# Decoder kernel on one core: the norm behind the second self-attention done batch by batch inside its loop, and the values' bias carried into the projection's bias

## The chip, the core and the metric

The kernel runs on one core of a Trainium2 chip. The metric is the device time in microseconds (us) of one execution. The kernel before has a median of 1484.53 us over 3 runs (1480.54 to 1486.04). TensorE (PE) multiplies and transposes into eight banks of PSUM; VectorE (DVE), ScalarE (ACT) and GpSimd (POOL) compute element by element, SyncE (SP) issues most transfers. Each engine works its own instructions in the order in which they are written, and semaphores are the only ties between them.

## The reference

x has 16 batches of 100 rows and 256 columns. It runs through six steps, each `x = x + f(layernorm(x))`: a gated recurrent attention, a cross-attention over 361 context rows with 16 heads, a product with quantised weights, a causal self-attention with 16 heads of 16 columns and a bias by distance, a cross-attention with one head and a mask, and a quantised feed-forward part. The change concerns the fourth step and the norm ahead of the fifth:

```python
qkv = x @ W_attn.T + b_attn
q, k, v = jnp.split(qkv, 3, axis=-1)
...
att = jax.nn.softmax(att, axis=-1)
y = jnp.einsum('bhqk,bhkd->bhqd', att, v)
y = y.transpose(0, 2, 1, 3).reshape(B, T, C)
y = y @ W_proj.T + b_proj
...
x = x + _L1_attn_ref(_layernorm(x, axis=-1), ...)
x = x + _L1_xattn_ref(_layernorm(x, axis=-1), ctx_1024, ctx_1024, ..., mask_BxS2_ik1)
```

The weights of a softmax row add up to one, so a bias on v comes out of the attention as that bias, and through the projection as `b_v @ W_proj.T`, the same for all rows.

## The kernel before

The program is written out engine by engine by hand; no scheduler or planner moves anything. Four stages matter.

Layer 0's cross-attention runs over 16 batches with 8 pairs of heads each (`in_pairs`; `pe_pair`, `act_pair`, `dve_pair` hold what each engine does for one pair). In the first batch TensorE also multiplies the distance bias with a mirror matrix, one fourth in each of the pairs 0 to 3 (`mirrored`, L985), and ScalarE copies it back (L1592). In a pair TensorE makes scores (L936), keys of the next batch (L745 to L747), transposes of the probabilities of the pair before (L944), values and the weighted sum (L952); VectorE takes the maxima (L2176), ScalarE the exponents (L1576) and later the copy pT (L1568, L1570).

The self-attention of layer 1 is the loop `for b in range(B)` that each engine has. For batch b TensorE makes the scores of b+1 (`head_scores`, L1150), transposes the exponents of b in four parts (`heads_transposed`, L1168), puts the output product of b-1 between them (`heads_output`, L1200), projects keys or queries for a later pair of batches (`keys_projected` L1109, `queries_projected` L1123; up to b = 12), weights the values (`heads_weighted`, L1186, into `Y_BANK`) and projects the values of b+2 (`values_projected`, L1136). VectorE scales the weighted heads of b-1 (`heads_scaled`: reciprocal L2276, product L2279), copies the values of b+1 with their bias (`values_out`, L2240), adds the distance bias to the scores of b+1 and takes their maxima (`biased` L2248, `highest` L2254), with `outputs_added` (L2285, x of b-1) between them, and takes statistics (L2290). GpSimd subtracts the maxima (L696), ScalarE makes the exponents (L1665) and copies the transposed parts (L1672).

Behind the loop stands the norm of all 16 batches: `norm(2)` on VectorE (aggregates L1822, reciprocal L1825, normalised rows `z` L1829), `all_transposes(2)` on TensorE (L738) and `all_copies` on ScalarE (L1401), which fill `zT`.

The last cross-attention runs in slots, one for each batch, four to a group (`in_slots`, `pe_slot` and so on). The first slot of a group multiplies the group's part of `zT` with `wqk` (L1268). SyncE fetches the feed-forward part's parked weights once x of the last batch is there (L579 to L582), and GpSimd splits them (L705, L707). In each slot VectorE scales the scores by the mask and adds its other form (L2323, L2325), takes the maximum (L2326), copies a transposed context part (L2330) and makes the masks of the next batch (L2346, L2347).

## Time and profile before

| | |
|---|---|
| median of 3 runs | 1484.53 us (1480.54 to 1486.04) |
| the profiled execution | 1487.75 us |
| its span | 1486.0 us |
| PE busy | 1283.6 us (86%) |
| DVE busy | 1038.8 us (70%) |
| ACT busy | 739.6 us (50%) |
| POOL busy | 252.7 us (17%) |
| mean granted TensorE clock | 0.935 |

The span is what the trace covers; the execution is 1.75 us longer than it. Busy shares are averages over stages with different limits, so the change is judged from the stretches that it touches. The granted clock is a share of TensorE's full speed.

### The profile page before, as it was taken

Reading aid. Unit: us, or ns where it says so; the run is one execution under the profiler, and the core shown is the slowest. Engines: PE = TensorE matmul, PEld = TensorE weight load, DVE = VectorE, ACT = ScalarE, POOL = GpSimd, SP = SyncE. Lnnn points to the kernel's source line nnn. Section 1 sums busy time; section 2 is a strip of 40 time slices with the busy share of each in tenths; the row PEclk is TensorE's granted clock in tenths of the full one; section 3 lists DMA queues with packets and bytes.
Section 4 is the critical chain, followed back from the end, with each engine's and each line's share of the span. In section 5 each row is a group of like instructions: output and inputs, shape, how many; then the busy total and the mean of one; then the engine's idle time right before and its main releaser. Section 6 shows DMA issues by size and latency. Waiting matters only on the chain.

```text
span 1486.0 us, 27736 instructions
## 1 busy us (share of the span) xinstructions
PE 1283.6 (86%) x9826; PEld 1092.9 (74%) x9826; DVE 1038.8 (70%) x2584; ACT 739.6 (50%) x1807; POOL 252.7 (17%) x312
## 2 busy tenths in 40 slices
PE   4889799896899999999999999999879978969319
PEld 4879788785778777877778787777667756759308
DVE  5865466643667776777777677777579976885974
ACT  4442423334565555555555555565446643426463
POOL 3335262524000000000000000000044422000100
PEclk9899899997899999999999999999789988989759
DMA  9000101030100000000000000000020011300001
GB/s 279 30 22 1 43 1 43 1 121 24 44 11 11 6 7 11 10 11 10 11 10 0 11 10 11 10 0 2 1 57 2 2 66 56 98 14 1 0 0 45
DMA packets 34547, 40.66 MB, mean 27 GB/s; under 512 B 4889, under 2 KB 29066, under 8 KB 34442
## 3 DMA queue, kind: packets, MB, share of 16 engines
q1 hardware_dynamic: 33614, 39.24, 8.7%
q8 instruction: 51, 0.84, 0.2%
q14 instruction: 54, 0.44, 0.1%
q10 hardware_dynamic: 828, 0.14, 0.1%
HBM read 35.36 MB, written 4.01 MB: 26 GB/s over the span
## 4 chain that ended last, share of the span: by engine, by line
PE 49%; DVE 18%; issue 6%; ACT 5%; DVEq 0%; POOL 0%; ACTq 0%; POOLq 0%
PE bank L745 8%; PE bank L746 7%; PE bank L747 7%; PE bank L952 4%; PE bank L936 4%; PE bank L944 3%; PE bank L912 2%; ACT prob L1576 2%; DVE amax L2359 2%; DVE nmx L2176 2%; PE bank L1168 1%; PE bank L1186 1%; DVE kTl L2072 1%; PE bank L973 1%; DVE prob L2193 1%
## 5 line engine op out<-in xcount | busy, mean ns | idle before, releaser
L1576 ACT ACTIVATE prob<-bank,nmx 100x361 f32<-100x361 f32 x256 | 142.7, 560 | 163.4 <-DVE nmx L2176 159.9
L2176 DVE TENSOR_REDUCE nmx<-bank 100x1 f32<-100x361 f32 x256 | 124.3, 527 | 22.3 <-PE bank L936 15.3
L671 POOL TENSOR_TENSOR frstd<-fmoments,eps 100x1 f32<-100x1 f32 x32 | 6.2, 194 | 672.1 <-DVE fmoments L2119 672.0
L745 PE MATMUL bank<-cxTh,wxkh 128*128 128x362 f32 x256 | 99.7, 390 | 2.7 <-DVE kTl L2072 2.7
L952 PEld LDWEIGHTS bank<-pT,vv 128*64 128x64 f32 (+1 forms) x1536 | 71.2, 139 | 38.3 <-issue 28.9
L952 PE MATMUL bank<-pT,vv 128*64 128x100 f32 (+1 forms) x1536 | 96.6, 261 | 2.4 <-DVE oTl L2071 2.4
L2193 DVE TENSOR_SCALAR prob<-prob,rsum 100x361 f32<-100x361 f32 x256 | 92.9, 405 | 4.5
L2071 DVE TENSOR_TENSOR oTl<-bank,oTh 128x100 fp32r<-128x100 f32 x128 | 32.9, 257 | 86.7 <-ACT oTh L1562 69.6
L745 PE MATMUL bank<-wxvh,cxTh 128*128 128x512 f32 (+1 forms) x192 | 84.5, 440 | 8.6 <-DVE vv L2100 8.6
L944 PE MATMUL bank<-ident,prob 100*128 100x100 f32 (+1 forms) x768 | 90.2, 253 | 1.6 <-DVE prob L2193 1.6
L944 PEld LDWEIGHTS bank<-ident,prob 100*128 100x128 f32 (+1 forms) x768 | 85.1, 152 | 7.0 <-DVE prob L2193 2.6
L1562 ACT CAST oTh<-bank 128x100 fp32r<-128x100 f32 x128 | 31.8, 249 | 112.2 <-PE bank L952 112.2
L746 PE MATMUL bank<-cxTl,wxkh 128*128 128x362 f32 x256 | 83.9, 328 | 0.0
L747 PE MATMUL bank<-cxTh,wxkl 128*128 128x362 f32 x256 | 83.8, 327 | 0.0
L2072 DVE SCALAR_TENSOR_TENSOR kTl<-bank,vec,kTh 128x362 fp32r<-128x362 f32 x128 | 75.4, 589 | 10.6 <-ACT kTh L1545 10.6
L1924 DVE SCALAR_TENSOR_TENSOR kv<-bank,vec,kv 128x400 f32<-128x400 f32 x32 | 20.2, 632 | 83.6 <-PE bank L747 83.5
L1545 ACT ACTIVATE kTh<-bank,vec 128x362 fp32r<-128x362 f32 x128 | 72.2, 564 | 11.8 <-PE bank L747 11.4
L747 PE MATMUL bank<-wxvh,cxTl 128*128 128x512 f32 (+1 forms) x192 | 75.9, 396 | 0.0
L746 PE MATMUL bank<-wxvl,cxTh 128*128 128x512 f32 (+1 forms) x192 | 75.6, 394 | 0.0
L912 PE MATMUL bank<-zT,wxq 128*128 (+1 forms) x256 | 58.9, 353 | 8.7 <-DVE oTl L2071 8.2
L696 POOL TENSOR_TENSOR s<-s,mx 100x400 f32<-100x400 f32 x64 | 54.2, 858 | 62.9 <-DVE mx L2254 61.1
L1568 ACT COPY pT<-bank 128x400 f32<-128x400 f32 x128 | 63.7, 498 | 1.6 <-PE bank L944 1.6
(388 smaller groups left out, 3796.4 us busy)
## 6 DMA issues: line engine op xcount, KB each, us to landing
cx<-in_ctx_dram SPq DMA_DIRECT2D x32, 128.0 KB, 2.1
xc<-in_ctx_dram SPq DMA_DIRECT2D x32, 128.0 KB
parked_weights<-parking SPq DMA_DIRECT2D x9, 256.0 KB, 5.6
mask_i<-in_mask_BxS_ik_dram SPq DMA_DIRECT2D x16, 141.0 KB
w<-in_L_attn_W_dram SPq DMA_DIRECT2D x2, 1024.0 KB, 13.6
cx<-in_ctx_dram SPq DMA_DIRECT2D x16, 105.0 KB, 2.0
xc<-in_ctx_dram SPq DMA_DIRECT2D x16, 105.0 KB
x<-in_x_dram SPq DMA_DIRECT2D x4, 400.0 KB
```

Source lines behind the costliest of these rows:

```text
L745: pe.matmul(o, wh, mh, start=start, stop=False)
L746: pe.matmul(o, wh, ml, start=False, stop=False)
L747: return pe.matmul(o, wl, mh, start=False, stop=stop)
L912: mm = pe.matmul(o[:, 0:2 * T], wxq[:, k, c * P:(c + 1) * P], zT[:, k, ds(first_row, 2 * T)], start=(k == 0), stop=(k == KD - 1))
L944: mm = pe.transpose(bank[T_BANKS[kt // 2]][0:r, col:col + T], prob[:, (2 * c + e) % 4, k0:k0 + r], ident[0:T, 0:T])
L952: mm = pe.matmul(bank[O_BANK][e * DH:(e + 1) * DH, 0:T], vv[0:r, kt, c * P + e * DH:c * P + (e + 1) * DH], pT[0:r, c % 2, kt, e * T:(e + 1 ...
L1545: nc.scalar.activation(kTh[:, c, :], src[:, 0:SP], ACT.Identity, bias=column("L0_xattn_bk", c)).then_inc(xa_kh, 1)
L1568: nc.scalar.copy(pT[:, c % 2, 0:2, :], bank[T_BANKS[0]][:, 0:4 * T].rearrange("p (k q) -> p k q", k=2))
L1576: nc.scalar.activation(prob[:, h % 4, :], bank[S_BANKS[e]][0:T, 0:S], ACT.Exp, bias=nmx[:, h:h + 1], accum_out=psum_[:, h:h + 1]).then_inc ...
L2072: return nc.vector.scalar_tensor_tensor(dst, src, bias, high.bitcast(F32), ALU.add, ALU.subtract)
L2176: nc.vector.tensor_reduce(nmx[:, h:h + 1], bank[S_BANKS[e]][0:T, 0:S], AX_X, ALU.max, negate=True).then_inc(xa_max, 1)
L2193: nc.vector.tensor_scalar(prob[:, h % 4, :], prob[:, h % 4, :], rsum[:, h:h + 1], None, ALU.mult).then_inc(xa_p, 1)
```

## The change

The norm of each finished batch moves into the self-attention's loop. VectorE takes its statistics as soon as its x is there (`row_moments_3`), GpSimd makes the reciprocal deviation (`rstd_of`), VectorE writes the normalised row (`row_normalised_3`), TensorE transposes it into `Y_BANK` (`row_transposes_3`) and ScalarE copies it into `zT` (`rows_copied_3`). The row of batch b-2 is worked on in turn b. The last two rows are worked on in the first two slots of the last cross-attention. The values are copied by ScalarE without bias (`values_copied`). The values' bias, spread on 100 columns in `fqT` by GpSimd, is multiplied with `wproj` in pair 4 of the first batch, and VectorE adds it to the projection's bias; so `b_attn` gives six rows to `vec` instead of four, and the transfer into `bv1` goes. The fetch of the parked weights waits for the last transposes. Renumbered counts and turns, and the bank that `both_transposes` is now given, are left out.

```diff
@@ -557,3 +556,2 @@
             sp.dma_start(bproj[:], a["L1_attn_b_proj"].partition_broadcast(T)).then_inc(relb_in, 16)
-            sp.dma_start(bv1[:], a["L1_attn_b_attn"][2 * D:3 * D].partition_broadcast(T)).then_inc(relb_in, 16)
             with sp.Fori(2, B) as b:
...
@@ -575,2 +573,3 @@
             sp.wait_ge(a1_x, B)
+            sp.wait_ge(ff_t, 3 * B)
             sp.wait_ge(park_out, 16 * 9)
...
@@ -664,2 +663,5 @@
+            value_bias = COL["L1_attn_b_attn"] + 2 * KD
+            nc.gpsimd.tensor_copy(fqT[:], vec[:, value_bias:value_bias + KD].unsqueeze(2).broadcast_to([P, KD, T])).then_inc(xa_bv, 1)
             def rstd_of(event, part):
...
@@ -677,2 +679,3 @@
                 pool.wait_ge(ff_q, 2 * j + 2)
+                pool.wait_ge(a1_sb, 5)
                 nc.gpsimd.tensor_tensor(x[:, j, :], x[:, j, :], bproj[:], ALU.add).then_inc(a1_rows, 1)
...
@@ -700,2 +703,6 @@
                     row_with_bias(B - 1)
+                if b > 1:
+                    rstd_of(2 * B + b - 1, 1)
+            rstd_of(3 * B - 1, 1)
+            rstd_of(3 * B, 1)
...
@@ -978,3 +985,8 @@
                 pe.wait_ge(ff_q, 2 * j + 2)
-                both_transposes(z_row)
+                both_transposes(z_row, W_BANK)
+            def row_transposes_3(b):
+                pe.wait_ge(ff_q, 2 * B + b + 1)
+                both_transposes(z_row, Y_BANK)
...
@@ -1015,2 +1027,8 @@
                     mirrored(p)
+                if starts and not odd and p == 4:
+                    pe.wait_ge(a1_sb, 4)
+                    pe.wait_ge(xa_bv, 4)
+                    for k in range(KD):
+                        mm = pe.matmul(bank[W_BANK][0:T, 0:D], fqT[:, k, :], wproj[:, k, :], start=(k == 0), stop=(k == KD - 1))
+                    mm.then_inc(a1_rb, 1)
                 if p == 2 and not (starts and not odd):
...
@@ -1038,3 +1056,3 @@
                     if k == 0 and starts and not odd:
-                        pe.wait_ge(a1_sb, 4)
+                        pe.wait_ge(a1_sb, 5)
                     if k == 0 and not starts:
...
@@ -1179,2 +1197,4 @@
                     pe.wait_ge(a1_kb, 2)
+                if b > 1:
+                    pe.wait_ge(ff_c, 2 * B + b - 1)
                 for part in range(2):
...
@@ -1229,2 +1249,5 @@
                     row_transposes_2(B - 1)
+                if b > 1:
+                    pe.wait_ge(a1_y, b)
+                    row_transposes_3(b - 2)
                 if b % 2 and b + 3 < B:
...
@@ -1237,5 +1260,3 @@
             heads_output(B - 1)
-            pe.wait_ge(a1_x, B)
-            all_transposes(2)
...
@@ -1265,2 +1286,3 @@
                 if there and r == 0:
+                    pe.wait_ge(ff_c, 2 * B + G * g + G)
                     for m in range(KD):
...
@@ -1293,2 +1315,8 @@
                     mm.then_inc(x1_u, 1)
+                if isinstance(g, int) and g == 0 and r < 2:
+                    if r:
+                        pe.wait_ge(ff_c, 3 * B - 1)
+                    row_transposes_3(B - 2 + r)
+                    if r:
+                        pe.wait_ge(ff_c, 3 * B)
...
@@ -1588,2 +1616,7 @@
+            def rows_copied_3(b):
+                act.wait_ge(ff_t, 2 * B + b + 1)
+                nc.scalar.copy(zT[:, :, T * b:T * (b + 1)], bank[Y_BANK][:, 0:KD * T].rearrange("d (k q) -> d k q", k=KD)).then_inc(ff_c, 1)
             def mirror_copied(j):
...
@@ -1660,2 +1693,14 @@
+            def values_copied(b):
+                act.wait_ge(a1_vm, b + 1)
+                if b == 0:
+                    act.wait_ge(a1_ones, 1)
+                if b > 1:
+                    act.wait_ge(a1_av, b - 1)
+                for e in range(2):
+                    heads = bank[TB[1]][0:T, 0:D].rearrange("k (n e d) -> k n e d", e=2, d=DH1)[:, :, e, :]
+                    ins = nc.scalar.copy(v1z[:, b % 2, :, e, DH1 * e:DH1 * (e + 1)], heads)
+                ins.then_inc(a1_v, 1)
             def head_exponents(b):
...
@@ -1675,2 +1720,3 @@
             queries_out(0)
+            values_copied(0)
             rows_copied(B - 2, zT[:, :, T * (B - 2):T * (B - 1)])
...
@@ -1680,2 +1726,4 @@
             for b in range(B):
+                if b + 1 < B:
+                    values_copied(b + 1)
                 heads_copied(b, 0)
...
@@ -1684,2 +1732,4 @@
                 heads_copied(b, 3)
+                if b > 1:
+                    rows_copied_3(b - 2)
                 if b == 1:
...
@@ -1693,3 +1743,2 @@
-            all_copies(2, TURN[2])
...
@@ -1721,2 +1770,4 @@
                     nc.scalar.copy(uxT[:, o], bank[6][:, 0:KD * T].rearrange("p (k q) -> p k q", k=KD)).then_inc(x1_uc, 1)
+                if isinstance(g, int) and g == 0 and r < 2:
+                    rows_copied_3(B - 2 + r)
...
@@ -2158,2 +2209,5 @@
                 final = ends and odd
+                if starts and not odd and p == 4:
+                    dve.wait_ge(a1_rb, 5)
+                    nc.vector.tensor_tensor(bproj[:], bank[W_BANK][0:T, 0:D], bproj[:], ALU.add).then_inc(a1_sb, 1)
                 if p == 2 and not starts:
...
@@ -2230,15 +2284,2 @@
-            def values_out(b):
-                dve.wait_ge(a1_vm, b + 1)
-                if b == 0:
-                    dve.wait_ge(a1_ones, 1)
-                if b > 1:
-                    dve.wait_ge(a1_av, b - 1)
-                for e in range(2):
-                    heads = lambda ap: ap.rearrange("k (n e d) -> k n e d", e=2, d=DH1)[:, :, e, :]
-                    ins = nc.vector.tensor_tensor(v1z[:, b % 2, :, e, DH1 * e:DH1 * (e + 1)], heads(bank[TB[1]][0:T, 0:D]),
-                                                  heads(bv1[:]), ALU.add)
-                ins.then_inc(a1_v, 1)
             def biased(b, j):
...
@@ -2268,2 +2309,4 @@
                 highest(b, 1)
+                if b > 2:
+                    row_normalised_3(b - 3)
                 biased(b, 3)
...
@@ -2286,8 +2329,15 @@
-            def row_stats_1(b):
+            def row_moments_3(b):
                 dve.wait_ge(a1_x, b + 1)
-                return nc.vector.bn_stats(stats_all[:, b, :], x[:, b, :])
+                link(nc.vector.bn_stats(fstats[:, 1, :], x[:, b, :]))
+                nc.vector.bn_aggr(fmoments[:, 1, :], fstats[:, 1, :]).then_inc(ff_v, 1)
+            def row_normalised_3(b):
+                dve.wait_ge(ff_r, 2 * B + b + 1)
+                dve.wait_ge(ff_t, 2 * B + b)
+                nc.vector.tensor_scalar(z_row[:], x[:, b, :], fmoments[:, 1, 0:1], frstd[:, 1:2], ALU.subtract,
+                                        ALU.mult).then_inc(ff_q, 1)
-            values_out(0)
             scores_out(0)
...
@@ -2299,3 +2349,2 @@
                 if b + 1 < B:
-                    values_out(b + 1)
                     scores_out(b + 1)
...
@@ -2306,9 +2355,11 @@
                     outputs_added(b - 1)
+                    row_normalised_3(b - 2)
                 if b:
-                    row_stats_1(b - 1)
+                    row_moments_3(b - 1)
             heads_scaled(B - 1)
+            row_normalised_3(B - 2)
             outputs_added(B - 1)
-            row_stats_1(B - 1)
+            row_moments_3(B - 1)
+            row_normalised_3(B - 1)
-            norm(2)
```

On TensorE, in one turn of the self-attention's loop, before (from the output product to the weighting; the names are output <- inputs):

```order
L1200 MATMUL bank<-wproj,y1T 100x256 [waits a1_kb,a1_y]
L1200 MATMUL bank<-wproj,y1T 100x256
L1168 MATMUL bank<-ident,s 100x100 [waits a1_ca,a1_exp]
L1168 MATMUL bank<-ident,s 100x100 x3
L1168 MATMUL bank<-ident,s 100x100 [waits a1_ca,a1_exp]
L1168 MATMUL bank<-ident,s 100x100 x3
L1123 MATMUL bank<-zT,wq 128x200 [waits a1_x,a1_kb]
L1123 MATMUL bank<-zT,wq 128x200 x3
L1186 MATMUL bank<-p1T,v1z 32x100 [waits a1_ones,a1_y,a1_v,a1_ca]
L1186 MATMUL bank<-p1T,v1z 32x100 x15
```

and now, the same piece of a turn with a projection of queries:

```order
L1220 MATMUL bank<-wproj,y1T 100x256 [waits a1_kb,a1_y]
L1220 MATMUL bank<-wproj,y1T 100x256
L1186 MATMUL bank<-ident,s 100x100 [waits a1_ca,a1_exp]
L1186 MATMUL bank<-ident,s 100x100 x3
L1186 MATMUL bank<-ident,s 100x100 [waits a1_ca,a1_exp]
L1186 MATMUL bank<-ident,s 100x100 x3
L966 MATMUL bank<-ident,z_row 128x100 [waits ff_q,a1_y]
L966 MATMUL bank<-ident,z_row 128x100
L1141 MATMUL bank<-zT,wq 128x200 [waits a1_x,a1_kb]
L1141 MATMUL bank<-zT,wq 128x200 x3
L1206 MATMUL bank<-p1T,v1z 32x100 [waits a1_y,a1_ones,ff_c,a1_v,a1_ca]
L1206 MATMUL bank<-p1T,v1z 32x100 x15
```

The transposes of `z_row` stand between the last transposes of exponents and the projection, and the weighting waits for ScalarE's count `ff_c`.

On VectorE, the same turn before, from the scaling of the heads on:

```order
L2279 TENSOR_TENSOR y1T<-bank,rs 128x200 [waits a1_pr,dve_link]
L2240 TENSOR_TENSOR v1z<-bank,bv 100x8x16 [waits a1_av,a1_vm]
L2240 TENSOR_TENSOR v1z<-bank,bv 100x8x16
L2248 TENSOR_TENSOR s<-bank,relb 100x400 [waits a1_t,a1_s]
L2248 TENSOR_TENSOR s<-bank,relb 100x400 [waits a1_t]
L2254 TENSOR_REDUCE mx<-s 100x4 [waits a1_sum]
L2285 TENSOR_TENSOR x<-bank,x 100x256 [waits a1_rows,a1_pr]
L2248 TENSOR_TENSOR s<-bank,relb 100x400 [waits a1_t]
L2254 TENSOR_REDUCE mx<-s 100x4 [waits a1_sum]
L2248 TENSOR_TENSOR s<-bank,relb 100x400 [waits a1_t]
L2254 TENSOR_REDUCE mx<-s 100x4 [waits a1_sum] x2
L2290 BN_STATS stats_all<-x 100x6 [waits a1_x]
```

and now:

```order
L2322 TENSOR_TENSOR y1T<-bank,rs 128x200 [waits a1_pr,dve_link]
L2289 TENSOR_TENSOR s<-bank,relb 100x400 [waits a1_t,a1_s]
L2289 TENSOR_TENSOR s<-bank,relb 100x400 [waits a1_t]
L2295 TENSOR_REDUCE mx<-s 100x4 [waits a1_sum]
L2328 TENSOR_TENSOR x<-bank,x 100x256 [waits a1_rows,a1_pr]
L2289 TENSOR_TENSOR s<-bank,relb 100x400 [waits a1_t]
L2295 TENSOR_REDUCE mx<-s 100x4 [waits a1_sum]
L2340 TENSOR_SCALAR z_row<-x,fmoments,frstd 100x256 [waits ff_t,ff_r]
L2289 TENSOR_TENSOR s<-bank,relb 100x400 [waits a1_t]
L2295 TENSOR_REDUCE mx<-s 100x4 [waits a1_sum] x2
L2333 BN_STATS fstats<-x 100x6 [waits a1_x]
L2334 BN_AGGR fmoments<-fstats 100x2 [waits dve_link]
```

The value copies are gone, `z_row` is written behind the sum of x and two further instructions, and an aggregate is added at the end.

On TensorE in pair 4 of the first batch of layer 0's cross-attention, now:

```order
L951 MATMUL bank<-ident,prob 128x100 [waits xa_pT,xa_p]
L951 MATMUL bank<-ident,prob 128x100 x3
L951 MATMUL bank<-ident,prob 105x100 x2
L1032 MATMUL bank<-wproj,fqT 100x256 [waits xa_bv,a1_sb]
L1032 MATMUL bank<-wproj,fqT 100x256
L752 MATMUL bank<-wxvh,cxTh 105x512 [waits xa_va]
```

The product with `fqT` is new and stands behind the transposes of probabilities. On VectorE at the head of the same pair, now:

```order
L2212 TENSOR_TENSOR bproj<-bank,bproj 100x256 [waits a1_rb]
L2122 TENSOR_TENSOR oTl<-bank,oTh 128x100 [waits xa_oh]
L2230 TENSOR_REDUCE nmx<-bank 100x1 [waits xa_s]
L2230 TENSOR_REDUCE nmx<-bank 100x1
L2243 RECIPROCAL rsum<-psum_ 100x2 [waits xa_exp]
```

VectorE's sum into `bproj`, which waits for that product (`a1_rb`), is new and stands ahead of the maxima of the pair.

## Rows read from the trace of the kernel before

**Rows 1.** Chain of waits, one batch of the self-attention: start us, us, what.

```profile
1153.39 1.51 PE bank L1186 x64
1154.90 1.04 PE bank L1136 x4
1155.94 0.87 PE bank L1150 x16
1156.81 0.48 PE bank L1168 x4
1157.32 0.52 PE bank L1168 x4
1157.84 0.86 PE bank L1200 x4
1158.71 0.69 PE bank L1168 x8
1159.40 1.51 PE bank L1123 x8
```

**Rows 2.** Timeline, VectorE, that batch: start us, us, engine line op out<-in [idle before <-releaser].

```profile
1154.97 1.41 DVE L2276 RECIPROCAL rs<-bank 128x200 f32<-128x200 f32 x1 [0.53 <-PE bank L1186]
...
1156.70 0.48 DVE L2240 TENSOR_TENSOR v1z<-bank,bv 100x128 f32<-100x128 f32 x2
...
1158.75 0.42 DVE L2285 TENSOR_TENSOR x<-bank,x 100x256 f32<-100x256 f32 x1
...
1160.05 0.56 DVE L2248 TENSOR_TENSOR s<-bank,relb 100x400 f32<-100x400 f32 x1
```

**Rows 3.** Tile z_row, VectorE: ns min/median/max, first and last start us.

```profile
L2154 DVE TENSOR_SCALAR z_row<-x,fmoments,frstd x16: 382/404/410, 498.1 to 1103.0; 100x256 f32 x12, 100x256 f32<-100x256 f32 x4
```

**Rows 4.** Chain of waits, from the last batches to the slots.

```profile
1199.27 1.40 DVE rs L2276
...
1206.10 1.40 DVE rs L2276
...
1213.88 1.12 PE bank L1200 x4
...
1219.31 5.58 PE bank L738 x32
...
1225.46 4.74 PE bank L1268 x8
...
1237.56 2.70 PE bank L1253 x4
...
1249.51 2.71 PE bank L1268 x8
```

**Rows 5.** Windows: stretch us, length, busy us of PE, PEld, DVE, ACT, POOL, PEclk, DMA.

```profile
1226.00:1228.00 2.00, 2.00 (x4) 1.01 (x3) 0.00 (x0) 0.00 (x0) 1.92 (x2) 0.50 0.00 0
```

**Rows 6.** Timeline, all engines, behind the self-attention.

```profile
1215.48 0.82 SPq L579 DMA_DIRECT2D wup<-parked_weights  x2
...
1224.93 1.46 POOL L705 CAST wgh<-wgate 128x1536 fp32r<-128x1536 f32 x1 [17.82 <-DMA wdown<-parked_weights]
...
1231.40 3.54 POOL L707 TENSOR_TENSOR wul<-wup,wuh 128x1536 fp32r<-128x1536 f32 x1
...
1231.69 3.46 DVE L2347 TENSOR_SCALAR mask_n<-mask_f 100x361 f32<-100x361 f32 x1
...
1233.80 1.28 ACT L1716 ACT_TABLE_LOAD   x1
...
1237.59 0.35 DVE L2347 TENSOR_SCALAR mask_n<-mask_f 100x361 f32<-100x361 f32 x1
```

**Rows 7.** Timeline, pair 4 of the first batch of layer 0's cross-attention.

```profile
423.52 0.98 DVE L2176 TENSOR_REDUCE nmx<-bank 100x1 f32<-100x361 f32 x2
...
424.51 0.69 PE L944 MATMUL bank<-ident,prob 100*128 100x100 f32 x6
...
426.52 0.54 PEld L952 LDWEIGHTS bank<-pT,vv 128*64 128x64 f32 x12 [0.38 <-ACT pT L1570]
```

More of the change, by code:

```diff
@@ L954, in weighted_pair, with both_transposes @@
                 mm.then_inc(xa_av, 1)
[L956 removed]
+            def both_transposes(src, o):
                 for k in range(KD):
[L959 removed]
+                    mm = pe.transpose(bank[o][:, k * T:(k + 1) * T], src[:, k * P:(k + 1) * P], ident[0:T, 0:T])
                 mm.then_inc(ff_t, 1)
```

27 lines of the change are left out of this document (12 added, 15 removed).

## The prediction, made before the changed kernel was run

> **What bounds the kernel now.** I read the chain of waits first, because it says which engine ends each stretch, then the timeline of the same stretch for the other engines, then the granted clock. The change touches three places. The largest is the self-attention of layer 1, 16 batches between about 1088 and 1215 us. One batch of its steady part is [rows 1]: the chain stays on TensorE for eight pieces, 1.51 + 1.04 + 0.87 + 0.48 + 0.52 + 0.86 + 0.69 + 1.51 = 7.48 us, each starting where the one before ends. They are in order: the weighting of batch b-1 (started 1153.39), the values of b+1 (1154.90), the scores of b+1 (1155.94), two transposes of exponents (1156.81, 1157.32), the output product of b-1 (1157.84), two more transposes (1158.71), a projection of queries or keys (1159.40), and then the weighting of b. So the loop is bound by TensorE, but only just: VectorE in the same batch has an idle time of 0.53 us ahead of its reciprocal and hardly any other [rows 2]. Its timing matters more than its sum: it adds the output product to x at 1158.75, that is 0.05 us after TensorE finished it (1157.84 + 0.86 = 1158.70).
>
> The second place is the passage to the last cross-attention [rows 4]. TensorE's last output product begins at 1213.88 and lasts 1.12 us; the next product of the chain that is not part of the norm begins at 1225.46. Between them stand statistics, the norm of all 16 batches and 32 transposes of 5.58 us. The clock granted there is 0.50, the lower of its two levels (1.2 against 2.4 GHz) [rows 5]. The third is the first batch of layer 0's cross-attention, where the mirrored bias is made [rows 7].
>
> **Part 1: the norm inside the loop.** Per batch VectorE gains an aggregate and a normalisation (0.40 us as for the other rows [rows 3]) and loses the two value copies, which stand between y1T and the sums (started 1156.70, 0.48 us) [rows 2]. The loss buys nothing in the steady part: behind it VectorE comes to the sum of x, and that waits for TensorE's output product. It only has a longer idle time there. What counts is where the normalisation stands. TensorE transposes the row of batch b-2 directly behind its last exponent transposes, before the projection, so it wants the row at 1158.71 + 0.69 = 1159.40. VectorE normalises that row behind the sum of x and two further instructions, at the place where a sum started at 1160.05 [rows 2]. 1160.05 + 0.40 = 1160.45, and with a handover of 0.07 us (an estimate from the 0.05 us above) TensorE can start at 1160.52, 1.12 us later than its queue is ready. Behind the waiting transposes are queued the projection, the weighting, the next values and scores; everything on VectorE's next turn waits for that weighting, so the loss is not made up, it comes again in each batch. The two transposes take 2/8 of 0.69 = 0.17 us [rows 1]. VectorE's added work itself fits in the longer period. A batch becomes 7.48 + 1.12 + 0.17 = 8.77 us, some 1.3 more; with the value copy on ScalarE now behind four exponents, and so a little late for the second transpose, I take 1.35. This holds for batches 2 to 12, which have a projection: 11 x 1.35 = 14.9 us.
>
> Batches 13 and 14 have none and are bound by VectorE now: 1206.10 - 1199.27 = 6.83 us from one reciprocal to the next [rows 4]. After the change they run 8.8 less the projection of 1.51, plus ScalarE's copy of the transposed row, which nothing covers any more since the weighting writes the same bank (0.45 us, an estimate from VectorE's sum on 256 columns, 0.42 [rows 2], and a handover). That is 7.75, or 0.9 more each; batch 15 has no scores either and I give it half of that: 2.3 us together. On the other side, at the loop's start, where VectorE sets the end, the two value copies (0.48 us each time [rows 2]) go from the path twice: -0.9.
>
> Sum of part 1: 14.9 + 2.3 - 0.9 = 16.3 us. Bounds: if the row were always ready in time, only 14 x 0.17 - 0.9 = 1.5 us would be left; if the wait also cost ScalarE's copy in each batch it would be 16.3 + 11 x 0.45 = 21.3. I keep 16.3, since each instant in it is a row of this loop.
>
> **Part 2: the passage.** Gone is 1225.46 - (1213.88 + 1.12) = 10.5 us. The product that follows took 4.74 us at the lower clock and takes 2.71 at full clock later on [rows 4]; TensorE now comes to it without the long idle stretch, so 2.0 more. GpSimd's splitting of the gate and up weights starts when 9 transfers have landed: issued from 1215.48, landed by 1224.93, 9.5 us on [rows 6]. In the present kernel one of its instructions (3.54 us from 1231.40) makes VectorE's mask instruction last 3.46 us instead of 0.35 [rows 6], and the scores that start at 1237.56 [rows 4] wait behind it: 3.1 us, which go at this place. In all 15.6. Against it: the last two rows are transposed within the first two slots (2 x 0.17), VectorE's last normalisation waits for TensorE's transposes of the row before (0.5, an estimate: a normalisation and its handover), and TensorE then waits for ScalarE's copy of batch 15, which stands behind an exponent and its table load of 1.28 us [rows 6]: 1.5, taken as that load and a handover. Balance -13.2 us.
>
> The collision is not gone, though. The transfers are now issued only behind the transposes of batch 15, and land 9.5 us later, in the fourth and fifth slots, where VectorE has little idle time. Two long instructions of about 3.5 us meet a mask instruction every 4 to 5 us. From nothing to two times 3.1 plus the short ones, 0 to 7 us; I take 3.5, one collision and a little, as in the present kernel. Part 2: -13.2 + 3.5 = -9.7 us, bounds -15 and -5 (the latter with the clock down at the product too).
>
> A sentence on a rule: the Trainium skill, page "SBUF — State Buffer", section "SBUF: two separate sides", says that VectorE and GpSimd lock one pair of ports for a whole instruction, and that VectorE's instructions with two SBUF inputs are held up as well. The mask's 3.46 us agrees with the lock; whether the addition of the mask, which has two such inputs, is held too, no row shows. By it there would be two exposed points in each slot and the 3.5 would be nearer 5, the whole sum 1.5 us longer.
>
> **Part 3: the bias of the values.** One copy on GpSimd (idle then) and one transfer less cost nothing. The new product of the value bias with the projection stands on TensorE behind the transposes of pair 4 of batch 0, and VectorE waits for it at the head of that pair, ahead of the maxima for which it was ready at 423.52 [rows 7]. The transposes start at 424.51 and take 0.69, the product takes 0.86 as the output product of the same shape [rows 1]; VectorE adds the result in 0.42 us, as for x [rows 2], and starts the maxima at about 424.51 + 0.69 + 0.86 + 0.42 + 0.05 = 426.53, 3.0 us late. Behind them stand the exponents and the rest of ScalarE's pair up to its copy pT, and TensorE's weight load at 426.52 waited for pT already [rows 7]. No cover: 3.0 us, once. Bounds 0.9 (only the product) and 5 (the clock falls in that wait).
>
> **Sum.** 16.3 - 9.7 + 3.0 = +9.6 us. The profiled execution took 1487.75 us (span 1486.0); with the change 1497.4. The median of the runs shown is 1484.53, 3.2 lower; on that footing 1494.1.
>
> **Rivals.** (A) The row is ready when TensorE wants it, because VectorE gets ahead within the loop. For it: VectorE loses 0.48 us of copies per batch. Against it: the sum of x waits for TensorE, so no lead can arise ahead of it. Then 1.5 + 3.0 - 9.7 = -5.2, 1479.3; with the better end of part 2 (-15) it would be 1474. (B) The collisions fall in idle time: part 2 is -13.2, the sum +6.1, 1490.6. For it: TensorE, not VectorE, ends the first slots after the product of the second group (2.71 us of cover [rows 4]). Against it: 0.35 us instructions every slot are hard to miss. (C) The waits of 1.1 us in each batch let the clock fall. In this kernel it is low in the stretch behind an idle time of 1219.31 - 1215.00 = 4.3 us [rows 4, 5], four times as long as the waits to come. A fall costs what the product shows, 2 us or more each time: with three of them +6, 1500; if it fell in all the loop, 1520 and above. (D) The move doesn't take the norm from the path, as the first slot waits for the last rows: but the first product reads only the first four batches, whose rows are long there. Then part 2 is 0 and the time 1504.
>
> **How the numbers follow.** The forecast has 0.62, (A) 0.14, (B) 0.14, (C) 0.07, (D) 0.03. Within 0.5% (7.4 us) of 1484.53 is 1477.1 to 1491.9, about what a measurement of this kernel can tell from no change. The forecast itself spreads by about 4 us, so that a quarter of it lies within 0.5%; (B) lies within it mostly, (A) half within and half below. Faster 0.10, same 0.31, slower 0.59. The likeliest case's own range is 1488 to 1501; the range given goes down to 1483, which takes in (B) and the upper edge of what lies towards (A), and up to 1502.
>
> **What would show it.** In the chain after: a batch alternates between TensorE and VectorE with the z_row normalisation in it, period about 8.8 us against 7.48; TensorE's idle time ahead of the z_row transposes about 1.1 us, 11 times, put down to VectorE's z_row. The steady loop's clock at 1.00. The product with wqk starting within 0.2 us of the last output product's end and taking about 2.7 us. A mask or sum instruction of VectorE of 2 to 3.5 us beside GpSimd's subtraction, in the fourth or fifth slot. A maximum in pair 4 of batch 0 that starts 3 us later than its scores. I am wrong if the batch stays under 8 us: then the normalisation is ready earlier than I read from the order, and the kernel is faster.

## The result, and the profile of the changed kernel

The changed kernel has a median of 1499.55 us over 4 runs (1495.02 to 1504.06), the kernel before, on the same chip, 1483.61 (1480.54 to 1486.04). The ratio is 1.0109 with a 95% interval of 1.0069 to 1.0148: slower by 15.9 us. The forecast was +9.6. The profiled executions, 1501.84 against 1487.75 us, differ by 14.1.

The page of the changed kernel, its line of engines (busy us, share of the span, instructions); the span is 1500.1 us.

```profile
PE 1288.7 (86%) x9830; PEld 1096.3 (73%) x9830; DVE 1040.7 (69%) x2551; ACT 742.1 (49%) x1844; POOL 264.3 (18%) x345
```

The shares say little: TensorE has the same 86% and the kernel is slower. The stages say more. I took the start of one instruction at each border in both traces and subtracted.

| stage | from, to before | from, to after | difference |
|---|---|---|---|
| up to the first product of the mirrored bias | 0, 407.3 | 0, 404.7 | -2.6 |
| to the first transposes of a z_row (layer 0, first pairs) | 506.9 | 506.3 | +2.0 |
| to the norm of batch 15 ahead of layer 1 | 1082.23 | 1080.19 | -1.4 |
| to the first weighting of the self-attention | 1099.66 | 1099.39 | +1.8 |
| the loop, to its last output product | 1213.88 | 1234.04 | +20.4 |
| the passage, to the second scores of the slots | 1237.56 | 1246.97 | -10.7 |
| the slots | 1319.72 | 1332.54 | +3.4 |
| to the end of the span | 1486.0 | 1500.1 | +1.3 |

Start marks are in us; each difference is that of the stage alone. The first and the third line are differences between two executions, not between the kernels: no changed instruction stands there that TensorE waits for, and in the traces of the experiments below the mark of the first line lies anywhere between 402.8 and 406.5.

**The loop.** The chain of waits of the changed kernel, one batch (start us, us, what), answers to [rows 1].

```profile
1161.17 1.51 PE bank L1206 x64
...
1166.51 0.36 PE bank L1186 x4
1166.87 0.02 issue
1166.89 0.56 DVE s L2289
1167.45 0.47 DVE mx L2295
1167.93 0.33 DVE z_row L2340
1168.26 0.14 issue
1168.40 0.36 PE bank L966 x2
1168.76 1.38 PE bank L1141 x8
```

Up to 1166.87 it is the chain of before, piece for piece. Then it leaves TensorE: in the middle of the last transposes it turns back to VectorE's sum, maximum and normalisation, and only z_row lets TensorE go on at 1168.40. The timeline of the two engines (the last column is idle time ahead of the instruction and what ended it) gives the wait its size; the first row answers to the reciprocal in [rows 2].

```profile
1162.75 1.41 DVE L2319 RECIPROCAL rs<-bank 128x200 f32<-128x200 f32 x1 [1.48 <-PE bank L1206]
...
1166.55 0.42 DVE L2328 TENSOR_TENSOR x<-bank,x 100x256 f32<-100x256 f32 x1 [0.36 <-PE bank L1220]
...
1167.85 0.40 DVE L2340 TENSOR_SCALAR z_row<-x,fmoments,frstd 100x256 f32<-100x256 f32 x1
```

```profile
1168.40 0.36 PE L966 MATMUL bank<-ident,z_row 100*128 100x100 f32 x2 [1.20 <-DVE z_row L2340]
...
1221.47 0.89 PE L1206 MATMUL bank<-p1T,v1z 100*32 100x100 f32 x32 [0.51 <-ACT zT L1620]
```

TensorE is idle for 1.20 us ahead of the transposes (the second row is from a batch without a projection and is read further down) and VectorE for 1.48 us ahead of its reciprocal (0.53 before). The two engines wait for each other in turn, once each per batch. The tile z_row in this trace sums TensorE's idle time ahead of it and how many times it came.

```profile
  DVE z_row L2340: 15.6, 13
```

A steady batch takes (1205.54 - 1117.04) / 10 = 8.85 us from weighting to weighting, against (1190.85 - 1115.99) / 10 = 7.49 before.

**The loop's end and the passage.** Windows of the changed kernel (stretch, length, busy us of PE, PEld, DVE, ACT, POOL, granted clock, DMA) answer to [rows 5].

```profile
1220.00:1222.00 2.00, 0.90 (x27) 0.77 (x31) 2.00 (x6) 1.00 (x3) 1.46 (x2) 1.00 0.00 0
1222.00:1224.00 2.00, 2.00 (x58) 1.85 (x48) 1.30 (x3) 1.44 (x4) 1.85 (x4) 0.78 0.04 8
1224.00:1240.00 16.00, 13.00 (x92) 8.91 (x91) 5.27 (x12) 2.51 (x6) 1.47 (x4) 0.50 0.00 1
```

The granted clock goes from its upper level (1.00, 2.4 GHz) to its lower (0.50, 1.2 GHz) from about 1223 on, while the loop is still running; in the kernel before the output product at 1213.88 still took 1.12 us [rows 4]. TensorE's timeline shows who pays, against 1.12, 4.74, 2.70 us in [rows 4]: the last output product takes nearly twice as long, the two behind it as long as before.

```profile
1234.04 2.03 PE L1220 MATMUL bank<-wproj,y1T 128*100 128x256 f32 x4 [1.92 <-DVE y1T L2322]
1235.86 5.00 PE L1290 MATMUL bank<-zT,wqk 128*128 128x400 f32 x8
...
1246.97 2.71 PE L1274 MATMUL bank<-xcT,qxT 128*100 128x361 f32 x4 [1.96 <-ACT zT L1620]
```

The product with wqk does follow the last output product at once, so the idle stretch and the 32 transposes of [rows 4] are gone. But it runs at the lower clock all the same.

**The slots.** VectorE and GpSimd in the fourth and fifth slots, with one row of TensorE, answering to [rows 6].

```profile
1256.61 3.44 POOL L714 TENSOR_TENSOR wgl<-wgate,wgh 128x1536 fp32r<-128x1536 f32 x1
...
1257.44 2.81 DVE L2397 TENSOR_SCALAR mask_f<-mask_i 100x361 f32<-100x361 int32 x1
...
1259.98 1.59 POOL L712 CAST wuh<-wup 128x1536 fp32r<-128x1536 f32 x1
1260.29 1.49 DVE L2398 TENSOR_SCALAR mask_n<-mask_f 100x361 f32<-100x361 f32 x1
...
1261.66 3.43 POOL L714 TENSOR_TENSOR wul<-wup,wuh 128x1536 fp32r<-128x1536 f32 x1
1261.81 0.53 DVE L2374 TENSOR_TENSOR sx<-bank,mask_f 100x361 f32<-100x361 f32 x1
1262.38 3.10 DVE L2376 TENSOR_TENSOR sx<-sx,mask_n 100x361 f32<-100x361 f32 x1
...
1266.59 1.82 PE L1274 MATMUL bank<-xcT,qxT 128*100 128x361 f32 x4 [2.90 <-issue]
```

In other slots the three long ones take 0.34, 0.35 and 0.54 us. They lose 2.5 + 1.1 + 2.6 = 6.2 us of VectorE's time. On TensorE (last row, the scores of the fifth slot) 2.90 us of idle time come of it, and the granted clock falls behind them, to 0.64 from 1268 to 1272. From the scores of the fourth slot to those of the sixth it takes 1272.58 - 1256.52 = 16.06 us, against 1259.15 - 1247.86 = 11.29 before: 4.8 more, 2.9 of waiting and 1.9 of lower clock. The stage as a whole is only 3.4 longer, because the slots around it are 1.4 us shorter than before. The addition with one input from PSUM (1261.81) starts while wul runs and takes its usual 0.53; the one with both inputs from SBUF ends 0.39 us after wul does.

**Pair 4 of layer 0.** VectorE and TensorE of the changed kernel, answering to [rows 7].

```profile
423.51 0.42 DVE L2212 TENSOR_TENSOR bproj<-bank,bproj 100x256 f32<-100x256 f32 x1 [4.43 <-PE bank L1032]
...
424.02 0.96 DVE L2230 TENSOR_REDUCE nmx<-bank 100x1 f32<-100x361 f32 x2
```

```profile
420.14 0.41 PE L943 MATMUL bank<-kTh,qTh 64*100 64x362 f32 x2
...
422.44 1.03 PE L1032 MATMUL bank<-wproj,fqT 128*100 128x256 f32 x4
...
424.80 0.74 PE L959 MATMUL bank<-pT,vv 128*64 128x100 f32 x12
...
425.89 0.41 PE L943 MATMUL bank<-kTh,qTh 64*100 64x362 f32 x2 [0.35 <-ACT prob L1604]
```

The sum of the bias product stands at the head of the pair and the maxima behind it, at 424.02. From the scores of pair 4 to those of pair 6 it took 430.72 - 422.74 = 7.98 us before and 430.19 - 420.14 = 10.05 after: 2.07 more.

### The profile page after: what moved, and what is told of

It is laid out like the page before. It is cut to its first block, busy times and chain, and to the rows that moved or that the text cites. A ratio compares the mean times of both kernels' runs of the same rounds, so it can differ in the third digit from the quotient of the medians.

```text
span 1500.1 us, 27828 instructions
## 1 busy us (share of the span) xinstructions
PE 1288.7 (86%) x9830; PEld 1096.3 (73%) x9830; DVE 1040.7 (69%) x2551; ACT 742.1 (49%) x1844; POOL 264.3 (18%) x345
## 4 chain that ended last, share of the span: by engine, by line
PE 51%; DVE 16%; issue 5%; ACT 5%; POOL 0%; DVEq 0%; ACTq 0%; POOLq 0%
PE bank L752 8%; PE bank L753 7%; PE bank L754 7%; PE bank L959 4%; PE bank L943 4%; PE bank L951 3%; PE bank L919 2%; ACT prob L1604 2%; DVE amax L2410 2%; PE bank L1206 2%; DVE nmx L2230 2%; DVE kTl L2123 1%; PE bank L1186 1%; PE bank L980 1%; PE bank L1274 1%
## 6 DMA issues: line engine op xcount, KB each, us to landing
w<-in_L_attn_W_dram SPq DMA_DIRECT2D x2, 1024.0 KB, 13.6
```

## The experiments

All kernels start from the changed one unless it is said otherwise. A ratio is to the kernel before, measured beside it.

### The row earlier, or wanted later

First edit: VectorE normalises z_row ahead of the sum of x.

```diff
                 highest(b, 0)
+                if b > 2:
+                    row_normalised_3(b - 3)
                 if b > 1:
                     outputs_added(b - 2)
                 biased(b, 2)
                 highest(b, 1)
-                if b > 2:
-                    row_normalised_3(b - 3)
...
                 if b == B - 1:
+                    row_normalised_3(b - 2)
                     outputs_added(b - 1)
-                    row_normalised_3(b - 2)
```

> VectorE writes z_row ahead of the sum of x instead of two instructions behind it; nothing else changes. Theory of the late row: TensorE's wait of 1.18 us ahead of the z_row transposes goes, a steady batch falls from 8.85 to about 7.7 us (7.48 of the kernel before, 0.17 of transposes, little else), the 14 batches give back some 15 us and the kernel takes about 1485. It should also keep the clock up in the last batches, another 2 to 5 us. Rival, that the loop is longer because ScalarE has the value copies and the row copies now: the period stays above 8.5 us and the wait moves to the exponents' transposes; time 1497 to 1500.

Measured: 1480.11 us (1471.91 to 1483.47, 10 runs), ratio 0.9963 (0.9943 to 0.9983). A batch takes 7.46 us, as before the change, and the chain has no piece of VectorE left in it.

```profile
1165.28 0.69 PE bank L1186 x8
1165.97 0.17 PE bank L966 x2
1166.14 1.38 PE bank L1127 x8
```

The transposes of z_row take 0.17 us, as summed, and start the moment the queue comes to them. So the place of one VectorE instruction of 0.40 us is worth 19 us here (medians of 1499.6 and 1480.1, each from its own comparison), and the loop from its first weighting to its last output product takes 114.6 us again (134.7 in the changed kernel, 114.2 before). That is 5 us more than the expectation had, as it took 7.7 us for a batch. The norm inside the loop costs 0.07 us a batch by itself: 7.46 against 7.39 in the kernel with the bias part alone (below). What did not come is the clock: the last output product still takes 2.03 us and the product with wqk 4.97, although no wait for z_row is left.

Second edit: VectorE as in the changed kernel, but TensorE takes the two z_row transposes behind the projection instead of ahead of it.

```diff
-                if b > 1:
-                    pe.wait_ge(a1_y, b)
-                    row_transposes_3(b - 2)
                 if b % 2 and b + 3 < B:
                     keys_projected((b + 3) // 2)
                 if b % 2 == 0 and b + 2 < B:
                     queries_projected(b // 2 + 1)
+                if b > 1:
+                    pe.wait_ge(a1_y, b)
+                    row_transposes_3(b - 2)
```

> TensorE transposes z_row behind the projection of keys or queries instead of ahead of it; VectorE's order stays. Late row: the projection (1.5 us) covers the wait, but ScalarE's copy of the transposed row (0.5 us with its handover) stands bare ahead of the weighting; a batch takes about 8.0 us, 11 batches give back some 9 us, about 1490. Rival of ScalarE's load: above 8.5 us, 1497 to 1500.

Measured: 1487.85 us (1483.45 to 1493.72), ratio 1.0029 (1.0012 to 1.0045), a batch of 8.02 us. The chain shows a second wait in place of the first: ScalarE's copy of the transposed row, which the projection had covered, is exposed because the weighting writes the same bank.

```profile
1161.21 0.19 PE bank L966 x2
1161.40 0.02 issue
1161.42 0.34 ACT zT L1620
1161.76 0.14 issue
1161.89 1.58 PE bank L1206 x64
```

0.19 + 0.02 + 0.34 + 0.14 = 0.69 us answers to the difference of 8.02 to 7.39 (a batch with the bias part alone, below), which is 0.63. The projection covers either the wait for z_row or the copy, not both; only an earlier row serves both.

### ScalarE's copies of the values

The two value copies go back to VectorE, without their bias.

```diff
-                if b + 1 < B:
-                    values_copied(b + 1)
...
                 if b + 1 < B:
+                    values_out(b + 1)
                     scores_out(b + 1)
```

> The value copies (still without bias) are on VectorE again; the norm stays in the loop. Late row: VectorE waits for the output product before the sum of x, so 0.48 us of copies ahead of it change nothing much: a steady batch stays at 8.8 to 8.9 us, the second exponent transpose loses its small wait in every other batch. Rival of ScalarE's load: with the copies off ScalarE the batch falls towards 8.3 us.

Measured: one run of 1492.52 us and a batch of 8.94 us, 0.09 longer. ScalarE's later exponents are not the cause of the long batch. The total of one run says nothing here: the changed kernel's own runs lie 9 us apart. The 0.09 us are small but not nothing: with the copies on ScalarE a batch is shorter by as much here as between the kernel before (7.49) and the one with the bias part alone (7.39). The prediction put it at nothing.

### The product of the bias

In one kernel only VectorE's sum of the bias product moves from the head of pair 4 to a place behind its key copies, later in the same pair.

```diff
-                if starts and not odd and p == 4:
-                    dve.wait_ge(a1_rb, 5)
-                    nc.vector.tensor_tensor(bproj[:], bank[W_BANK][0:T, 0:D], bproj[:], ALU.add).then_inc(a1_sb, 1)
...
                     keys_low(pair + PAIRS0, p, bank[K_BANK])
+                if starts and not odd and p == 4:
+                    dve.wait_ge(a1_rb, 5)
+                    nc.vector.tensor_tensor(bproj[:], bank[W_BANK][0:T, 0:D], bproj[:], ALU.add).then_inc(a1_sb, 1)
```

> VectorE adds the product of the value bias at the end of pair 4 instead of at its head. Late maxima: the scores of pair 5 start 1.3 us sooner after the last mirror product than in the changed kernel (8.3 us there, 7.0 in the kernel before), less the product itself, which TensorE has to spare: 7.0 to 7.5 us. Rival, that TensorE's product itself is the cost: 8.0 us or more. The total changes by less than a measurement shows.

Measured: 1495.68 us in one run. From the scores of pair 4 to those of pair 6 it takes 429.46 - 420.62 = 8.84 us: 0.86 more than before the change, as much as the product takes, and 1.21 less than in the changed kernel. By the mark of the expectation, from the start of the last mirror product to the scores of pair 5, it is 425.94 - 418.1 = 7.8 us. That lies between the 7.0 to 7.5 looked for and the rival's 8.0: the late maxima are the larger part, but TensorE has no time to spare for the product.

The other way round, the kernel before with the bias part alone (the value copies without bias on ScalarE, the product and its sum; the norm stays behind the loop):

```diff
+                    for k in range(KD):
+                        mm = pe.matmul(bank[W_BANK][0:T, 0:D], fqT[:, k, :], wproj[:, k, :], start=(k == 0), stop=(k == KD - 1))
+                    mm.then_inc(a1_rb, 1)
...
-                    values_out(b + 1)
```

> The kernel before with the bias part alone: values copied by ScalarE, the product and the sum in pair 4, the norm of all batches behind the loop as before. The late row is the loop's whole cost, so a steady batch stays at 7.4 to 7.5 us, and pairs 4 and 5 of the first batch take the 2.1 us more that they take in the changed kernel. Rival, that the copies on ScalarE lengthen the loop: 7.7 us or more.

Measured: one run of 1483.33 us beside a median of 1483.11 for the kernel before. Pairs 4 to 6 take 428.36 - 418.31 = 10.05 us, exactly what they take in the changed kernel, so the 2.07 belong to this part. A batch of the loop takes 7.39 us against 7.49, and the loop to its last output product 112.8 against 114.2, which gives 1.5 of that back. This half of the change is neutral by itself, as far as one run can tell.

### The wait in the second slot

Three edits together: the early row, the late bias sum, and TensorE's wait for ScalarE's copy of batch 15 moved from the second slot to the third.

```diff
                     row_transposes_3(B - 2 + r)
-                    if r:
-                        pe.wait_ge(ff_c, 3 * B)
...
                     pe.wait_ge(x1_pc, c + 1)
+                    if isinstance(g, int) and g == 0 and r == 2:
+                        pe.wait_ge(ff_c, 3 * B)
```

> Three edits together: z_row ahead of the sum of x, the bias sum at the end of pair 4, and TensorE's wait for ScalarE's copy of batch 15 moved from the end of slot 1 to slot 2, ahead of the product that overwrites the bank. If the wait in slot 1 costs what the trace of the changed kernel shows (TensorE idle 1.96 us ahead of the scores that follow, put down to ScalarE's zT), the scores of slot 2 start about 1.5 us sooner after the first wqk product; against the kernel with the early row alone the time falls by 1 to 3 us, to 1477 to 1479. Rival, that VectorE's copy of the context part ends last there in any case: no gain from this wait, 1479 to 1480.

Measured: 1471.62 us (1471.36 to 1473.63, 6 runs), ratio 0.9926 (0.9909 to 0.9942). That is 8.5 us below the early row alone as first measured, and 5 below what was expected. To see which of the two additions does it, each was then run without the other.

> The early row and the moved wait, with the bias sum at the head of pair 4. The three edits together came to 1471.6 and the early row alone to 1480.1, 8.5 us between them, of which the bias sum explains 1.2 by the pairs' starts. If the moved wait is the rest, with the clock that no longer falls behind it (scores of slot 2 in 1.43 us instead of 2.7), this kernel takes 1472 to 1475. Rival, that the rest is spread between runs of the same program: 1477 to 1480.

> The early row and the bias sum at the end of pair 4, with the wait in slot 1 as in the changed kernel. By the first theory 1478 to 1480, the early row alone less 1.2 us; TensorE idle about 2 us ahead of slot 2's scores and these at the lower clock again. By the rival 1475 to 1478.

Measured: early row and moved wait 1472.42 us (1470.23 to 1476.61, 5 runs), ratio 0.9934 (0.9921 to 0.9946); early row and late bias sum 1471.85 (1469.38 to 1482.48, 9 runs), ratio 0.9941 (0.9923 to 0.9959). Each alone reaches what both reach together, so they do not add, and 8 us cannot be the length of either wait. The first of the two lies where it was expected; the second lies below both its 1478 to 1480 and the rival's 1475 to 1478, so the theory that the moved wait is worth the difference fell with it. The scores behind the wait are these, with the early row and late sum (first row) and with the early row alone (second, from the first experiment's trace):

```profile
1221.49 1.46 PE L1274 MATMUL bank<-xcT,qxT 128*100 128x361 f32 x4 [1.96 <-ACT zT L1620]
```

```profile
1226.48 2.73 PE L1274 MATMUL bank<-xcT,qxT 128*100 128x361 f32 x4 [1.97 <-ACT zT L1620]
```

The same wait of 1.96 us stands ahead of both; one product has the full clock behind it, the other half. The wait's length is not what differs. The trace of the three edits shows what moving the wait is worth by itself:

```profile
1222.55 1.43 PE L1274 MATMUL bank<-xcT,qxT 128*100 128x361 f32 x4 [1.68 <-DVE xcT L2381]
```

TensorE still idles for 1.68 us, now for VectorE's copy of the context part. So 0.3 us are gained and not 1.5: that experiment's rival, that this copy ends last there in any case, holds for the wait, though its time of 1479 to 1480 does not.

### The same program twice

So the early row alone was run again, beside the one with the late bias sum, on one chip.

> The kernel with z_row normalised ahead of the sum of x and nothing else changed, the same program as in the first comparison (where it had a median of 1480.1 us, with single runs at 1472 and at 1481), now beside the one that has the late bias sum as well, on one chip. Theory: where the clock falls between 1210 and 1240 us differs from execution to execution and from chip to chip, and the late bias sum is worth about 1.2 us; then this kernel is within 3 us of its neighbour of this comparison, near 1473. Rival: the late bias sum shifts the phase of the clock's fall and is worth 8 us by it; then this kernel is at 1479 to 1482 again and its neighbour at 1472.

> The kernel with z_row ahead of the sum of x and the bias sum late, as in the comparison before. By both theories about 1472; by the first within 3 us of the kernel without the late bias sum, by the rival 7 to 10 us below it.

Measured: early row alone 1479.39 us (1471.83 to 1484.44, 12 runs), ratio 0.9972 (0.9955 to 0.9989); with the late sum 1473.31 (1471.26 to 1475.02, 6 runs), ratio 0.9934 (0.9917 to 0.9950). The gap of 6 us comes back, so it is no matter of the chip: the theory of this comparison (within 3 us) fell, and its rival has the better of it, with 6 us for the 7 to 10 it gave. That the late sum does it by shifting the clock's low stretch is not shown by the times. There are two parts to it in the traces.

One is at the loop's start. Both kernels reach the loop with the clock low, but at other times: the granted clock is 0.90 from 1084 to 1088 and 0.50 from there to 1100 with the early row alone, and 0.50 from 1084 to 1092 and 1.00 again from 1096 with the late sum. Windows and timeline of the early row alone:

```profile
1096.00:1100.00 4.00, 3.77 (x26) 3.18 (x29) 0.90 (x5) 1.06 (x3) 0.77 (x3) 0.50 0.02 4
...
1096.36 3.04 PE L1141 MATMUL bank<-zT,wq 128*128 128x200 f32 x8 [0.23 <-DVE x L2200]
1099.33 1.56 PE L1206 MATMUL bank<-p1T,v1z 100*32 100x100 f32 x32
```

and with the late sum:

```profile
1096.00:1100.00 4.00, 4.00 (x92) 3.13 (x92) 2.32 (x4) 2.87 (x8) 0.14 (x1) 1.00 0.01 2
...
1094.45 1.62 PE L1141 MATMUL bank<-zT,wq 128*128 128x200 f32 x8 [0.22 <-DVE x L2200]
1096.00 0.89 PE L1206 MATMUL bank<-p1T,v1z 100*32 100x100 f32 x32
```

From the norm of batch 15 (1080.19 and 1078.30) to the second weighting (1108.32 and 1104.28) it takes 28.13 and 25.98 us. That is 2.15 us for the same instructions. The first weighting's first half took 0.89 us in the traces of all five kernels with the late sum. Of the seven without it (the kernel before left out) five show 1.3 to 1.6 us (the changed kernel, the early row twice, the early row with the moved wait, the bias part alone), but two show 0.9 (transposes late, values on VectorE), one of them with the changed kernel's own code up to the loop. So this too is a matter of the single execution, and the late sum goes with the good outcome each time it was seen. With the 1.9 us that the late sum is ahead by 1080 (1.2 of them its own), 4.0 of the 6 us are found.

The other part is at the loop's end, and it differs between two executions of the very same program (on two chips). The early row alone, profiled in the first comparison and in this one:

```profile
1215.40 4.97 PE L1290 MATMUL bank<-zT,wqk 128*128 128x400 f32 x8
```

```profile
1215.96 3.33 PE L1290 MATMUL bank<-zT,wqk 128*128 128x400 f32 x8
...
1225.39 1.46 PE L1274 MATMUL bank<-xcT,qxT 128*100 128x361 f32 x4 [1.96 <-ACT zT L1620]
```

To the third scores of the slots (1231.69 and 1229.33) the first needs 2.9 us more from there, and its whole span is 5.3 us longer. The runs spread in the same way: of the 22 runs of the early row alone, 15 are above 1478 us; of the 15 with the early row and the late sum one is; of the 17 with the moved wait (with and without the late sum) none. The mean granted clock of the runs goes with it: 0.934 to 0.940 in those 15 and 0.936 in that one, 0.940 to 0.944 in the other 7 and 0.941 to 0.945 in the other 14. Where in the span the clock was low is known only for the runs that were profiled. How the late sum and the moved wait make the good case more frequent is open. The moved wait's one trace has the slow start of the loop (1.56) and is its slowest run.

### GpSimd's instructions in pieces

On top of the three edits, GpSimd's four instructions over 128x1536 are written as eight pieces each.

```diff
-                nc.gpsimd.tensor_copy(high[:], w[:]).then_inc(f1_w, 1)
+                parts = [slice(96 * i, 96 * i + 96) for i in range(8)]
+                for c in parts:
+                    ins = nc.gpsimd.tensor_copy(high[:, :, c], w[:, :, c])
+                ins.then_inc(f1_w, 1)
...
```

> As the run before, and GpSimd does each of the four long instructions on the gate and up weights (1.46 and 3.5 us) in eight pieces. If VectorE is held for the whole of one GpSimd instruction, the additions of the mask and the mask instructions that lasted 3.10 and 1.49 us in the changed kernel fall to 1 us or less, and 2 to 3 us come back in the slots: about 1475. If it were only a shared bandwidth, the sum of VectorE's excess would stay at some 3.7 us and so would the time.

Measured: 1471.53 us (1470.80 to 1472.44), ratio 0.9922 (0.9906 to 0.9938). The tile mask_n and the sum that reads it (ns min/median/max), without the pieces and with them:

```profile
L2398 DVE TENSOR_SCALAR mask_n<-mask_f x16: 347/349/3492, 1218.8 to 1295.9; 100x361 f32<-100x361 f32 x16
L2376 DVE TENSOR_TENSOR sx<-sx,mask_n x16: 533/535/1106, 1220.7 to 1296.9; 100x361 f32<-100x361 f32 x16
```

```profile
L2403 DVE TENSOR_SCALAR mask_n<-mask_f x16: 347/349/624, 1218.2 to 1294.1; 100x361 f32<-100x361 f32 x16
L2381 DVE TENSOR_TENSOR sx<-sx,mask_n x16: 533/535/789, 1220.2 to 1295.1; 100x361 f32<-100x361 f32 x16
```

The hold lasts as long as one instruction of GpSimd: 3.49 us beside subtractions of 3.44 and 3.61, and 0.62 beside pieces of 0.56 and 0.62 on average. That shows the cause of the long masks. But GpSimd needs 15.4 us for its four steps instead of 10.1, the slots are only 1.3 us shorter (102.6 against 103.9), and the total is the same; the 2 to 3 us looked for did not come. In the kernel with the three edits the collision falls otherwise than in the changed one: its scores wait for 0.7, 0.5 and 0.2 us behind it and not for 2.90, so there was less to gain.

## Why the prediction came out as it did

**The loop, steady part: right.** The row is late for the reason given, 1.20 us of idle time against 1.12 forecast, and a batch takes 8.85 us against the 8.8 the text looks for. The first experiment takes away the lateness alone and gets the 7.46 us back. 13.6 us of difference in ten batches and 1.4 in the one ahead of them make 15.1 for the 14.9 of the sum.

**The loop's two ends: wrong by nearly 6 us.** The start was to give 0.9 us back for the value copies. From the norm of batch 15 to the second weighting it took 1108.47 - 1082.23 = 26.24 us before and 1108.08 - 1080.19 = 27.89 after, 1.65 more. The projection ahead of the first weighting ran at half clock (3.04 us instead of 1.62), and part of that weighting too. Where the clock was up, with the late sum, the same stretch took 25.98 us, and in the trace with the transposes late, whose code is the changed kernel's up to there, 1105.53 - 1079.49 = 26.04: without the clock's share 0.2 to 0.3 us come back, not 0.9.

The end was 2.3 us in the sum. From the last weighting of the steady part to the start of the last output product it took 1213.88 - 1190.85 = 23.03 us before and 1234.04 - 1205.54 = 28.50 after, 5.5 more. The exposed copy is there with 0.51 us for the 0.45 estimated, and the first two of these batches are each 1.2 us longer and not 0.9. The rest is the clock, which fell at 1223: batch 14's output product takes 2.03 us instead of 1.11 and the last weighting 2.92 instead of 1.62. That is what rival (C) says, at one place only; it was priced for the loop or not at all.

Why the clock falls there is open. In the eleven traces with the norm inside the loop the last output product takes 1.92 to 2.03 us, in the two with the norm behind it 1.11 and 1.13. But it is not TensorE's wait for z_row: with the early row that wait is gone, TensorE's idle times in the last three batches (0.78, 0.78, 1.20, 0.78, 1.92) are within 0.15 us of those before the change (0.63, 0.63, 1.22, 0.63, 1.93), and the product takes 2.03 all the same.

**The passage: mis-sized, -10.7 for -13.2.** The idle stretch and the transposes went, as summed. What failed is the step "the product that follows ... takes 2.71 at full clock": it took 5.00, no less than before, and none of its 2.0 us came. It was argued that TensorE comes to it without the long idle stretch; but the clock was already low from the loop's end. Ahead of its fall at 1223 TensorE had stood idle for 1.20 and 0.51 us in each of the two batches, behind it for 0.5, 0.6 and 1.9. The last output product cost another 0.9 us by the clock. Against these, the rest of the stretch came to 0.5 us less than in the sum, although the wait for the copy took 1.96 us for 1.5.

**The collision: near in the sum, 3.4 for 3.5, and in part by luck.** It came in the fourth and fifth slots, as said. At its place it cost 4.8 us, 2.9 of waiting and 1.9 of lower clock, which the sum did not have; 1.4 us gained in the slots around it, which the sum did not have either, bring that to 3.4. The rule that the prediction weighed, the Trainium skill, page "SBUF — State Buffer", section "SBUF: two separate sides", puts instructions of VectorE with two SBUF inputs under the same lock; the trace agrees, with 3.10 us for the sum of sx and mask_n and 0.53 for the one that reads PSUM. By the rule the term would have been 5, which is near the 4.8 of the place, though a part of these is clock.

**The bias product: mis-sized, 2.1 for 3.0.** The step that failed is the last one, "no cover". The weight load of [rows 7] at 426.52 has "ACT pT" as its releaser, and I took that pT for the one of the pair whose maxima are late. In the changed kernel the same kind of product starts at 424.80, ahead of that pair's copies: it belongs to the pair before. TensorE therefore had work left, and waited only 0.35 us for the exponents and 0.73 for the low keys of the next pair. The late sum splits the 2.07 in 0.86 of product and 1.21 of waiting.

**The total.** The errors of +2.5 and +3.2 at the loop's ends and +2.5 in the passage go one way, the -0.9 of the bias product the other; with stretches that drift between executions (-2.6, -1.4, +1.3) they make 14.1 for 9.6 between the profiled runs, and 15.9 between the medians. Most of the three errors that go one way is one thing: half clock at both ends of the loop. Rival (A) is not the changed kernel but the one with the early row: 1480.1 us against the 1479.3 worked out for it. Its condition, the row in time, was priced well; that the total agrees so closely is luck in part, since the start of the loop and the passage miss there as they do here.

The best kernels found have the early row with the late bias sum, the moved wait or both. With both it is 1471.6 us, 0.7% below the kernel before (0.6 to 0.9%).

## What to carry to other kernels

Work that is moved into a loop is priced by the instant at which it is wanted and the instant at which it is ready, not by its length: 0.40 us of VectorE cost 1.36 us in each batch behind two other instructions and nothing ahead of them. Where a wait on one engine is covered by work that also covers the hand-on to a third, move the producer forward rather than the consumer back. And where a stage ends with several engines waiting for one another in turn, read the granted clock there before you price the next product at full clock; and look at how the single runs lie before you credit a small edit with several us.

## What the hardware showed that was not expected

The granted clock's low stretch is not fixed by the program. Two executions of the same kernel have the product with wqk in 4.97 and in 3.33 us, and its 12 runs on one chip spread over 12.6 us (1471.8 us at a mean granted clock of 0.944, 1484.4 at 0.935), while the six with all three edits, on another chip, lie within 2.3 us. What tips it in one execution or the other, no run here separates.

GpSimd's pieces cost more than the whole: eight subtractions of 128x192 take 5.0 us together and one of 128x1536 takes 3.6, eight copies 3.0 against 1.5.
